# The x1 rows of the end pass: 25 loads over tiles 8 to 56 in place of 13 loads at tiles 8 to 20

**Trace summary.** The page is one execution under the profiler, slowest core; times in us unless marked ns, Lnnn a source line. Parts: engine busy times, 40 slices in busy tenths (PEclk is TensorE's granted clock), DMA queues, the critical chain, the costliest instruction groups (busy, mean ns, idle before and its releaser), DMA issues.

```text
span 1252.9 us, 26862 instructions
## 1 busy us (share of the span) xinstructions
PE 1088.9 (87%) x6460; PEld 949.9 (76%) x6461; DVE 838.2 (67%) x3164; ACT 650.1 (52%) x1974; POOL 804.0 (64%) x1030
## 2 busy tenths in 40 slices
PE   2002999999999999999999998889999999999935
PEld 1002888888888888888888888879999999999911
DVE  4989999799979979992577801476322222247788
ACT  5864565666566656656655524222233232345554
POOL 4786666666676666666866335556666666656686
PEclk7555999999999999999999999899999999999965
DMA  9995758777686867459411047765666666688855
GB/s 318 278 309 168 288 206 308 272 279 271 224 301 230 311 250 257 178 215 320 147 40 46 26 164 256 263 224 197 208 214 207 216 208 211 215 290 295 278 180 157
DMA packets 131330, 282.73 MB, mean 226 GB/s; under 512 B 25900, under 2 KB 38576, under 8 KB 131114
## 3 DMA queue, kind: packets, MB, share of 16 engines
q1 hardware_dynamic: 94230, 218.41, 49.9%
q0 software_dynamic: 26048, 43.47, 11.3%
q10 hardware_dynamic: 10964, 19.96, 4.5%
HBM read 167.27 MB, written 114.25 MB: 225 GB/s over the span
## 4 chain that ended last, share of the span: by engine, by line
PE 40%; POOL 29%; issue 17%; DVE 4%; ACT 4%; DMA 4%; POOLq 1%; SPq 0%; DVEq 0%; ACTq 0%
PE ps L1327 16%; PE ps L1335 15%; POOL mem L636 12%; DMA mem<-in_dst_dram,mem 2%; POOL mem L698 2%; POOL mem L681 2%; POOL mem L700 2%; PE ps L1216 2%; PE ps L1313 2%; PE ps L1202 2%; PE ps L1204 2%; ACT mem L852 2%; POOL mem L623 1%; POOL mem L689 1%; POOL mem L674 1%
## 5 line engine op out<-in xcount | busy, mean ns | idle before, releaser
L1054 ACT ACTIVATE mem<-ps,mem 128x128 f32<-128x128 f32 x452 | 129.3, 368 | 284.3 <-PE ps L1327 283.5
L1327 PEld LDWEIGHTS ps<-mem 128*128 128x128 f32 x1808 | 219.9, 193 | 19.3 <-issue 12.7
L1327 PE MATMUL ps<-mem 128*128 128x128 f32 x1808 | 223.8, 278 | 10.9 <-issue 10.4
L1335 PE MATMUL ps<-mem 128*128 x904 | 214.7, 381 | 0.8 <-issue 0.7
L1424 DVE TENSOR_TENSOR_SCAN mem<-ps,mem 128x80 f32<-128x80 f32 x960 | 208.0, 316 | 0.3
L1202 PE MATMUL ps<-mem 128*128 128x250 f32 x800 | 205.4, 379 | 3.1 <-ACT mem L952 1.7
L1428 DVE TENSOR_TENSOR_SCAN mem<-ps,mem 128x80 f32<-128x80 f32 x960 | 208.0, 342 | 0.0
L1204 PE MATMUL ps<-mem 128*128 128x250 f32 x800 | 202.2, 375 | 0.0
L1216 PE MATMUL ps<-mem 128*125 128x256 f32 x800 | 181.6, 380 | 0.7 <-ACT mem L952 0.7
L1335 PEld LDWEIGHTS ps<-mem 128*128 128x128 f32 x904 | 163.6, 191 | 19.2 <-issue 1.3
L1202 PEld LDWEIGHTS ps<-mem 128*128 128x128 f32 x800 | 151.2, 192 | 21.0 <-ACT mem L952 2.6
(11 more groups left out here) (282 smaller groups left out, 1712.9 us busy)
## 6 DMA issues: line engine op xcount, KB each, us to landing
mem<-in_L_ffn_w_dram SPq DMA_DIRECT2D x129, 512.0 KB, 9.8
run_sum<-mem SPq DMA_DIRECT2D x80, 480.0 KB, 5.5
run_max<-mem SPq DMA_DIRECT2D x80, 480.0 KB
mem<-in_edge_attr_dram SPq DMA_DIRECT2D x72, 480.0 KB
mem<-expert_rows SPq DMA_DIRECT2D x26, 256.0 KB, 5.3
x_rows<-mem ACTq DMA_DIRECT2D x25, 256.0 KB, 3.8
x_normed<-mem ACTq DMA_DIRECT2D x25, 256.0 KB, 2.8
mem<-in_x_dram ACTq DMA_DIRECT2D x24, 256.0 KB
```

The costliest lines, as they stand in the source:

```text
L1054: ins = act.activation(hT[b][:, c, :], bank(2 + b, c * P, (c + 1) * P), ACT.Relu, bias=eb1c[:, bass.ds(e, 1), c])
L1327: ins = pe.matmul(bank(2 + b, f * P, (f + 1) * P), w1now[q][:, c, f * P:(f + 1) * P], XgT[b][:, c, :], start=(c == 0), stop=(c == DC - 1))
L1335: ins = pe.matmul(bank(6 + b, 0, D), hT[b][:, c, :], w(c * D, D), start=(c == 0), stop=(c == FC - 1))
```

**Old kernel.**

| what | value |
|---|---|
| time, median of 3 runs | 1259.35 us (1257.04 to 1261.62) |
| the profiled execution: its own time | 1254.82 us |
| its span in the trace | 1252.9 us |
| mean granted TensorE clock | 0.93 |
| PE busy | 1088.9 us (87%) |
| DVE busy | 838.2 us (67%) |
| POOL busy | 804.0 us (64%) |
| q1, the queue of SP's transfers | 218.41 MB, 49.9% of 16 engines |

**Computes.**

```python
def moe(x1):                          # x1 = x + gnn(layernorm(x), ...), 6250 x 256
    xn = layernorm(x1)
    vals, idx = top_k(xn @ gate_w + gate_b, 2)       # 2 of 16 experts for each row
    w = softmax(vals)
    h = relu(einsum('sh,ehf->sef', xn, w1) + b1)     # w1: 16 x 256 x 512
    o = einsum('sef,efh->seh', h, w2) + b2           # w2: 16 x 512 x 256
    y = xn + sum_k w[k] * o[idx[k]]
    return x1 + layernorm(y) * gamma + beta
```

**Patch.** SP loads the x1 rows one pair of tiles at a time (256 KB, the last one too) instead of two at a time (512 KB), and behind the weights of every second expert tile from 8 to 56 instead of every tile from 8 to 20. The loads of tiles 28 to 51 stand in SP's loop. The two waits for the rows count 25 loads instead of 13.

```diff
-    X1_LOADS = [(n, min(n + 2, MACROS)) for n in range(0, MACROS, 2)]
+    X1_FROM, X1_TO = 8, 60
...
-            def load_x1(n):
-                m0, m1 = X1_LOADS[n]
-                sp.dma_start(x1_rows(m0, m1, P).rearrange("p (i a) d -> p i a d", a=2), batch_rows(x1_d, m0, m1)).then_inc(fx_got, 16)
+            def load_x1(m):
+                sp.dma_start(FX1all[:, bass.ds(2 * m, 2)].rearrange("p (i a) d -> p i a d", a=2), by_pair(x1_d)[bass.ds(m, 1)].rearrange("i p a d -> p i a d")).then_inc(fx_got, 16)
+
+            def first_and_x1(i, h, q):
+                first_weights(i, h, q)
+                if q % 2 == 0:
+                    load_x1(h * 2 + (q - X1_FROM) // 2)
...
-                if 8 <= i < 8 + len(X1_LOADS):
-                    load_x1(i - 8)
-            in_fours(sp, 52, first_weights, first=28)
+                if i >= X1_FROM and i % 2 == 0:
+                    load_x1((i - X1_FROM) // 2)
+            in_fours(sp, 52, first_and_x1, first=28)
             sp.wait_ge(texp_ready, 2)
-            in_fours(sp, WHOLE + 6, first_weights, first=52)
+            for i in range(52, X1_TO):
+                first_weights(i, i // 4, i % 4)
+                if i % 2 == 0 and (i - X1_FROM) // 2 < MACROS:
+                    load_x1((i - X1_FROM) // 2)
+            in_fours(sp, WHOLE + 6, first_weights, first=X1_TO)
...
-                    act.wait_ge(fx_got, len(X1_LOADS) * 16)
+                    act.wait_ge(fx_got, MACROS * 16)
...
-            pe.wait_ge(fx_got, len(X1_LOADS) * 16)
+            pe.wait_ge(fx_got, MACROS * 16)
```

**Forecast.** The prediction took TensorE to bound the stage: 5.57 + 1.65 us nearly gone and about 2 of 4.00 us, about 9 us, taken as 8. So 1259.35 - 8 = 1251 us, range 1246 to 1259 us.

**After the run.** The kernel needs nearly the same time, 0.44% less.

The changed kernel takes 1253.17 us (median of 7 runs, 1251.49 to 1255.95) where the kernel before takes 1259.35 us (7 runs, 1256.72 to 1261.98). The ratio is 0.9956 with a 95% interval of 0.9937 to 0.9975: 6.2 us less, 0.4%.

What follows compares the result with a forecast made beforehand.

Steps and rivals of the forecast that it cites:

- its two terms: TensorE's stops at tiles 8 and 15: 5.57 + 1.65 us nearly gone, and about 2 of 4.00 us gone.
- The main cause: Expert tiles beside x1 loads: 512 KB of x1 per tile slows scatters, so VectorE's additions wait 5.71 and 3.05 us.
- the first stop: TensorE at tile 8: the 5.57 us stop and 1.65 us of slow matmuls behind it should nearly vanish.
- The second term: TensorE at tile 15: the stop of 4.00 us should shrink by about 2 us.
- 1 us was taken off: Whole kernel: of about 9 us gained, 8 were taken, for what the remaining loads still delay.
- the routing work on VectorE: Ahead of TensorE's stop at tile 8: routing work follows the late addition, delaying VectorE's row copy to 786.10 us.
- the moved loads cost nothing: Later tiles, DMA 0.63 busy: about a sixth more traffic, scatters have two tiles to land, nothing lost.
- The strongest way to a slower time: Later tiles: 18 loads each delay a scatter some 0.7 us, 13 us in all, ending near 1267 us; slower 0.07.
- all of it lies on the path to the end: Expert stage: the whole gain lies on TensorE's path and moves the kernel's end, 8 us.

**Why the prediction was right in its sum, and wrong in its two terms.**

1251 us were predicted, in a range of 1246 to 1259 us, and 1253.17 us were measured; 8 us were to be gained from 1259.35 us, and 6.2 came (ratio 0.9956, 0.9937 to 0.9975).

The main cause is the one that was named: beside dense x1 loads the scatters of expert rows land late, and with two result buffers VectorE's bias addition waits for the scatter of two tiles before. Four result buffers, with every dense load left where it was, brought tiles 2 to 28 from 116 to 118 us down to 110.2 us, as much as taking all x1 loads out of these tiles (110.3 us). VectorE's 21.6 us of waits for scatters went to none, and the kernel took 1252.61 us (0.9948, 0.9929 to 0.9967). Cutting the dense loads in two halves changed nothing (1258.03 us, 0.9994), so it is the bytes per tile and not the size of a load.

In the first trace of the kernel before, GpSimd's timeline and VectorE's show one scatter issued 1.3 us before the first dense load starts (at 768.89 us), and the two after it:

```profile
767.61 1.00 POOL L758 DMA_INDIRECT expert_rows<-mem  x1 [0.16 <-issue]
770.32 1.00 POOL L758 DMA_INDIRECT expert_rows<-mem  x1 [0.16 <-POOL mem L740]
775.47 0.18 POOL L740 COPY mem<-mem 128x1 uint32<-128x1 uint32 x1 [2.80 <-DMA mem<-x_normed,mem]
776.36 1.00 POOL L758 DMA_INDIRECT expert_rows<-mem  x1 [0.70 <-DMA expert_rows<-mem]
```

```profile
770.25 0.42 DVE L1707 TENSOR_TENSOR mem<-ps,mem 128x256 f32<-128x256 f32 x1 [1.42 <-DMA expert_rows<-mem]
776.22 0.42 DVE L1707 TENSOR_TENSOR mem<-ps,mem 128x256 f32<-128x256 f32 x1 [4.23 <-DMA expert_rows<-mem]
```

The first released its addition after 2.6 us (767.61 to 770.25), the second after 5.9 us (770.32 to 776.22), and the third, whose addition began at 782.70 us, after 6.3 us. The same two scatters, in a kernel that loads no x1 rows ahead of tile 30:

```profile
770.40 1.00 POOL L760 DMA_INDIRECT expert_rows<-mem  x1 [0.16 <-issue]
775.20 1.00 POOL L760 DMA_INDIRECT expert_rows<-mem  x1 [2.24 <-DVE mem L1709]
```

```profile
776.31 0.43 DVE L1709 TENSOR_TENSOR mem<-ps,mem 128x256 f32<-128x256 f32 x1 [1.70 <-DMA expert_rows<-mem]
779.44 0.43 DVE L1709 TENSOR_TENSOR mem<-ps,mem 128x256 f32<-128x256 f32 x1 [2.03 <-DMA expert_rows<-mem]
```

The second takes 5.9 us here as well, so that one is not the loads' doing; the third takes 4.2 us in place of 6.3. Nor is the flight of the scatter the whole delay. With dense loads the third was issued 5.7 us after the addition that filled its buffer had ended (770.67 us), and 2.80 us of that GpSimd waited for a gather of rows to land (the row at 775.47 us). The waits of this copy for gathers come to 9.4 us from 764 to 826 us before the change and to 2.4 us after it. So a result reaches DRAM late for two reasons, a late issue and a slow scatter; the deeper buffer hides both, and how much each is worth was not separated.

The Trainium skill, page "DMA: Bandwidth & Descriptors", section "Queues, rings and completion order", says that a DMA engine takes turns between the queues that have work for it, a packet at a time. A scatter on GpSimd's queue that takes 6.3 us beside SP's dense loads, and 4.2 us without them, agrees with shared engines; no run here shows the turns themselves.

Step by step:

- The step that was mis-sized is the first stop. The prediction put 5.57 us of stop and 1.65 us of slow matmuls at tile 8 down to the loads, 7.2 us that should nearly vanish. From tile 2 to tile 9, a stretch that holds both, the three traces with dense loads and two buffers take 33.0 to 36.4 us (mean 34.8), the changed kernel and one with the same 13 loads of 512 KB spread over every fourth tile 32.3 and 32.6 us: 2.4 us gained. A kernel with no x1 load ahead of tile 30 still takes 32.4 us there. In its trace, as in six others of the eight, one addition, at tile 3 or 5, waits 3.35 to 4.07 us for something that the profile does not name, and TensorE takes 21.4 to 23.7 us from tile 2 to 7. The first trace of the kernel before, on which the prediction was built, has no such wait and takes 20.2 us; its x1 loads began 12.0 us after tile 2, those of the second trace 16.7 us after it, and what it lost stands in one stop. So the 7.2 us were the price in that one execution. What the unnamed wait is, and whether the change gains more where it is missing, stays open.
- The second term was too small, by what it left out. The prediction took 2 of the 4.00 us of stop at tile 15. From tile 9 to 16 dense loads take 33.1 to 36.4 us (mean 34.5), spread ones 30.8 and 31.9 us: 3.1 us gained. The stop itself went from 3.08 to 4.00 us in three traces to 2.26 and 2.50 us in two, 1.3 us on the mean; a kernel with no load there still stops for 2.24 us, for the routing work. The rest came from the slow matmuls behind that stop, which the sum did not count: from tile 15 to 16 it was 5.47 to 6.81 us and is 4.27 us. The granted clock from 818 to 823 us was 0.76 in the first trace and is 1.00 in the kernel after.
- The two stretches together give 5.5 us, beside the 6.2 us of the medians. One term was 4.8 us too large and the other 1.1 us too small, and 1 us was taken off without a row for it: that the sum came near is in part luck.
- That the routing work on VectorE is part of the mechanism was only half right. Moved as they were to tiles 30 to 42, where there is none, the dense loads cost 4.8 us all the same (tiles 28 to 46: 72.70 in place of 67.90 us), and the kernel took 1259.25 us, as before (1.0007, 0.9992 to 1.0022).
- That the moved loads cost nothing held: tiles 28 to 56 take 105.2 us before and 105.3 us after, with the DMA engines 0.77 busy from 884 to 960 us in place of 0.63. The strongest way to a slower time, some 0.7 us lost beside each of the later loads, did not come. No row stood behind those 0.7 us, and its end near 1267 us takes some 5 us off 1259.35 + 13 us that it does not name.
- That all of it lies on the path to the end held in the medians, not in the one pair of profiles: tiles 88 to 112 took 90.8 us in the first trace of before, 94.0 in its second and 94.5 in that of after, all long past the last x1 load.

Two things do not fit so simple an account. Four buffers also shorten tiles 88 to 112, where no x1 load runs, to 89.8 us, so not all of what they gain is owed to the loads. And four buffers with the loads spread take 1248.18 us, 4.4 us less than with the loads dense, though tiles 2 to 28 are 2.2 us longer; whether that is chance was not settled.

**What to carry to other kernels.**

A store from a double buffer is a deadline: two tiles, 7.5 us here at 3.73 us each, less the time until the store is issued. Loads that nobody needs soon belong where they leave that store time to land, or the buffer is made deeper; here the first gave 6.2 us and the second 6.1, each alone (the second in part at tiles that have no such loads). Before a stop in a trace is put down to a cause and priced, compare a stretch that begins well ahead of it, in a second trace of the same kernel if there is one: the stop can be a matter of that one execution, as the 5.57 us at tile 8 were, which came to 2.17 us in the next trace.

**What was not expected of the hardware.**

Dense transfers are not slow in themselves. With four result buffers the DMA engines ran at 0.94 and 321 GB/s from 781 to 823 us, and TensorE was busy 39.20 of the 42 us; with two buffers the same loads came at 0.75 and 258 GB/s in that window and left TensorE busy for 32.42 us. The saturation was not the limit, the wait for one small transfer was.

TensorE's sixteen matmuls behind a long stop took up to 3.76 us in place of 1.95 (behind stops of 3.08 to 5.57 us, 2.79 to 3.76 us), but not for long: behind the 5.57 us the granted clock was 0.61 from 786 to 791 us and 1.00 from 792 to 800 us. With two buffers, stops of up to 2.50 us left 2.02 to 2.05 us; with four, stops of 2.26, 2.44 and 2.68 us were followed by 3.10, 2.98 and 2.56 us.
